# Attention: queries and keys of a head group projected once for both token tiles, from rounded high and low parts; other orders in the recurrent stage

**Trace summary.** One profiled execution on the slowest core, in us unless ns is written; L12 is line 12 of the kernel. 1 busy time (PEld: TensorE's weight loads), 2 busy tenths in 40 slices (PEclk: granted clock), 3 DMA queues, 4 the chain that ended last, 5 costly groups with the idle time before them and its releaser, 6 DMA issues. The chain is left out here.

```text
span 1250.6 us, 22581 instructions
## 1 busy us (share of the span) xinstructions
PE 1117.0 (89%) x7986; PEld 931.1 (74%) x7986; DVE 770.3 (62%) x2353; ACT 650.1 (52%) x1287; POOL 429.0 (34%) x475
## 2 busy tenths in 40 slices
PE   4899999996799999992999999999998369999996
PEld 3667777774699999991777777777776249999996
DVE  3577777773265646433578778778776436566534
ACT  2577777772243434431757657657664024454542
POOL 1355555553241411105354454454332235111101
PEclk9799999999699999995999999999999569999998
DMA  3200000001210000001000000000000111000000
GB/s 82 66 1 0 0 0 0 0 1 34 60 43 1 1 2 1 1 1 42 9 2 26 1 1 26 1 2 1 1 2 1 35 42 60 1 10 1 10 1 18
DMA packets 23626, 18.36 MB, mean 15 GB/s; under 512 B 3400, under 2 KB 22384, under 8 KB 23536
## 3 DMA queue, kind: packets, MB, share of 16 engines
q1 hardware_dynamic: 23536, 17.19, 4.6%
HBM read 16.13 MB, written 1.05 MB: 14 GB/s over the span
## 5 line engine op out<-in xcount | busy, mean ns | idle before, releaser
L625 DVE SCALAR_TENSOR_TENSOR tokens_a<-ps,gates,tokens_a 128x128 f32<-128x128 f32 x512 | 144.1, 344 | 213.6 <-PE ps L521 210.9
L313 POOL TENSOR_TENSOR probs<-probs,rden 128x1024 f32<-128x1024 f32 x64 | 121.3, 1895 | 145.1 <-DVE rden L291 145.1
L418 POOL TENSOR_TENSOR norm<-norm,neg_half 128x4 f32<-128x4 f32 x36 | 36.6, 1018 | 360.0 <-DVE norm L414 360.0
L551 ACT ACTIVATE tokens_b<-ps,cols 128x512 f32<-128x512 f32 x128 | 81.1, 684 | 124.9 <-PE ps L513 124.9
L551 ACT ACTIVATE f_hidden<-ps,cols 128x512 f32<-128x512 f32 x128 | 81.1, 684 | 100.3 <-PE ps L513 100.3
L521 PEld LDWEIGHTS ps<-f_W,f_hidden 128*128 128x128 f32 x1024 | 123.9, 191 | 5.4 <-ACT f_hidden L551 0.4
L521 PEld LDWEIGHTS ps<-e_W,tokens_b 128*128 128x128 f32 x1024 | 124.0, 192 | 5.0
L242 ACT ACTIVATE probs<-ps,nm 128x256 f32<-128x256 f32 x256 | 118.3, 481 | 13.3 <-DVE nm L285 13.3
L521 PE MATMUL ps<-f_W,f_hidden 128*128 128x128 f32 x1024 | 124.5, 275 | 0.0
L521 PE MATMUL ps<-e_W,tokens_b 128*128 128x128 f32 x1024 | 124.4, 275 | 0.0
L235 ACT COPY probsT<-ps 128x1024 f32<-128x1024 f32 x64 | 64.8, 1013 | 70.2 <-PE ps L207 70.1
(11 more groups left out here) (229 smaller groups left out, 2665.8 us busy)
## 6 DMA issues: line engine op xcount, KB each, us to landing
e_W<-in_L_ffn_w_dram SPq DMA_DIRECT2D x32, 128.0 KB, 2.3
f_W<-in_L_ffn_w_dram SPq DMA_DIRECT2D x32, 128.0 KB, 2.4
m_cw<-in_L_attn_conv_w_dram SPq DMA_DIRECT2D x4, 768.0 KB, 4.1
in_all<-in_L_attn_in_w_dram SPq DMA_DIRECT2D x1, 1288.0 KB, 7.2
x_all<-in_L_attn_X_dram SPq DMA_DIRECT2D x4, 256.0 KB, 3.6
out_dram<-x_all SPq DMA_DIRECT2D x4, 256.0 KB, 2.3
Wq<-in_L_attn_Wq_dram SPq DMA_DIRECT2D x1, 512.0 KB, 5.1
Wpost<-in_L_attn_Wpost_dram SPq DMA_DIRECT2D x4, 128.0 KB, 5.2
```

Of the source, the lines that this page charges most:

```text
L313: g.tensor_tensor(slot, slot, rden[:, j1 % 4, :].rearrange("p (w o) -> p w o", o=1).broadcast_to([P, W, 256]), ALU.mult).then_inc(s["n_rea ...
L551: last = a.activation(self.mem.hidden[:, k % 2, h, :], self.H[:, k % 2, h, :], self.func, bias=self.bias_of(n, h))
L625: last = v.scalar_tensor_tensor(out=acc[:, t, :], in0=self.Y[:, j % 2, t * P:(t + 1) * P], scalar=self.gates(of)[:, t, gate:gate + 1], in1 ...
```

**Timings so far.**

- median of 3 runs: 1255.43 us (1253.04 to 1256.14)
- the profiled execution: 1252.33 us, span 1250.6 us
- mean granted clock of TensorE: 0.944
- TensorE busy: 1117.0 us (89%)
- VectorE busy: 770.3 us (62%)
- ScalarE busy: 650.1 us (52%)
- GpSimd busy: 429.0 us (34%)

**Task.**

```python
def _L0_attn_ref(X, Wq, Wk, Wv, Wpost):            # X: 8 x 256 x 128, 16 heads in 4 groups, width 64
    Q = (X @ Wq).reshape(n, s, 4, 4, 64)
    K = (X @ Wk).reshape(n, s, 4, 64)
    V = (X @ Wv).reshape(n, s, 4, 64)
    raw = jnp.einsum('bsgwe,btge->bstgw', Q, K * scale)
    attn = jax.nn.softmax(raw, axis=2)
    A = jnp.einsum('bstgw,btge->bsgwe', attn, V).reshape(n, s, 1024)
    return X + A @ Wpost

x = x + _layernorm(_L0_attn_ref(_layernorm(x), ...))   # attention
x = x + _layernorm(_L0_ffn_ref(_layernorm(x), ...))    # 16 experts, the 4 best
x = x + _layernorm(_L1_attn_ref(_layernorm(x), ...))   # 4 layers: projection, convolution, recurrence over time
x = x + _layernorm(_L1_ffn_ref(_layernorm(x), ...))    # 8 experts, the 2 best
```

**Patch.** The normalised, transposed tokens and the weights of queries, keys and values are split into a rounded part (fp32r) and the remainder, and each projection is the sum of three fp32r products in the place of one fp32 product. Queries of a group are projected once for both of its token tiles (256 columns), behind the scores of the group's first tile; VectorE's copies of keys and queries move behind the reduction and the reciprocal. The first block works in quarters and makes the low parts on GpSimd; the weights are loaded in that block. Some buffers move: the raw weights lie in the probabilities' buffer until these are written, others beneath tiles that are first used later. In the recurrent stage ScalarE computes the B and C activation ahead of the next unit's normalisation, and VectorE has shift, mean square, statistics and residual in other places.

```diff
@@ attention, TensorE
-            def project(k, j, b):
-                g, st = j // 2, j % 2
-                wait(pe, s["ql_sb"], k)
-                for c in range(2):
-                    last = pe.matmul(Qp[:, c, :], w["Wq"][:, (g * 2 + c) * P:(g * 2 + c + 1) * P],
-                                     nT[:, bass.ds(b * 256 + st * P, P)], start=True, stop=True)
-                if st == 0:
-                    wait(pe, s["a_ready"], k - 5)
-                    last = pe.matmul(Kp, w["Wkk"][:, g, :, :].rearrange("p r e -> p (r e)"),
-                                     nT[:, bass.ds(b * 256, 256)], start=True, stop=True)
+            def project(n, g, b):
+                wait(pe, s["ql_sb"], n)
+                high, low = nTh[:, bass.ds(b * 256, 256)], nTl[:, bass.ds(b * 256, 256)]
+                for c in range(2):
+                    cols = slice((g * 2 + c) * P, (g * 2 + c + 1) * P)
+                    pe.matmul(Qp[:, c, :], w["Wqh"][:, cols], high, start=True, stop=False)
+                    pe.matmul(Qp[:, c, :], w["Wql"][:, cols], high, start=False, stop=False)
+                    pe.matmul(Qp[:, c, :], w["Wqh"][:, cols], low, start=False, stop=True)
+                kh, kl = (x[:, g, :, :].rearrange("p r e -> p (r e)") for x in (w["Wkh"], w["Wkl"]))
+                pe.matmul(Kp, kh, high, start=True, stop=False)
+                pe.matmul(Kp, kl, high, start=False, stop=False)
+                pe.matmul(Kp, kh, low, start=False, stop=True).then_inc(s["qk_mm"], 1)
...
-                    if ahead:
-                        project(*ahead)
+                    n, g, st = b * G + j // 2, j // 2, j % 2
+                    ahead = next_group(j, b) if st == 0 else None
...
                     last.then_inc(s["s_mm"], 1)
+                    if ahead:
+                        wait(pe, s["a_ready"], k - 4)
+                        project(*ahead)
...
-                    if now:
-                        if ahead and ahead[1] % 2 == 0:
-                            pe.wait_ge(s["k_sb"], keys(ahead[1], ahead[2]))
+                    if now and ahead:
+                        pe.wait_ge(s["k_sb"], 2 * ahead[0] + 2)
@@ attention, VectorE, in each step
-                    if ahead and ahead[1] % 2 == 0:
-                        copy_k(*ahead)
-                    if ahead:
-                        high_q(ahead[0], ahead[1])
                     v.wait_ge(s["s_mm"], k + 1)
...
                     v.reciprocal(rden[:, j1 % 4, :], den[:, j1 % 4, :]).then_inc(s["r_ready"], 1)
-                if ahead:
+                if ahead and j % 2 == 0:
+                    copy_k(ahead[0], ahead[1])
+                    high_q(ahead[0], ahead[1])
+                if ahead and j % 2 == 1:
                     low_q(ahead[0], ahead[1])
@@ first block: GpSimd, and the product on TensorE
+            def low(q):
+                g.wait_ge(s["nT_sb"], q + 1)
+                g.wait_ge(s["high_sb"], q + 1)
+                g.tensor_tensor(nTl[:, group(q)], nT[:, q % 2, :], nTh[:, group(q)].bitcast(F32), ALU.subtract).then_inc(s["low_sb"], 1)
+            root(0)
+            root(1)
+            g.wait_ge(s["wv_high"], 1)
+            g.tensor_tensor(w["Wvl"][:], w["Wv"], w["Wvh"][:].bitcast(F32), ALU.subtract).then_inc(s["wv_low"], 1)
+            root(2)
+            low(0)
+            root(3)
+            low(1)
...
+            g.tensor_tensor(flat(w["Wkl"][:]), flat(w["Wkk"]), flat(w["Wkh"][:]).bitcast(F32), ALU.subtract).then_inc(s["wk_low"], 1)
+            low(2)
...
+            g.tensor_tensor(w["Wql"][:], w["Wq"], w["Wqh"][:].bitcast(F32), ALU.subtract).then_inc(s["wq_low"], 1)
+            low(3)
...
+                    pe.matmul(results[:, at:at + 256], nTh[:, tile], w["Wvh"][:], start=True, stop=False)
+                    pe.matmul(results[:, at:at + 256], nTh[:, tile], w["Wvl"][:], start=False, stop=False)
+                    last = pe.matmul(results[:, at:at + 256], nTl[:, tile], w["Wvh"][:], start=False, stop=True)
@@ recurrent stage, ScalarE
+                    if p == 0 and exists(U):
+                        silu(U, BC)
                     if p == 0 and exists(U + 1):
                         normalise(U + 1)
                     if p == 0 and exists(U):
-                        silu(U, BC)
                         silu(U, X0)
@@ recurrent stage, VectorE
+                    if p == 0 and exists(U + 1):
+                        shift(U + 1)
                     if p == 1 and exists(U):
                         decays_split(U)
                     if M >= 0:
                         begin(g, M, p)
-                    if p == 0 and exists(U + 1):
-                        shift(U + 1)
                     if p == 0 and exists(U):
                         softplus(U)
-                    if g >= 1:
-                        mean_square(g - 1)
                     if M >= 0:
                         weights(g)
                     if g >= 1:
-                        residual(g - 1)
+                        mean_square(g - 1)
                     if p == 1 and exists(U + 2):
                         statistics(U + 2)
+                    if g >= 1:
+                        residual(g - 1)
```

More of the change, by code:

```diff
@@ L47, in __init__, with beneath @@
         self.nc, self.ctx, self.tensors, self.sems = nc, ctx, ctx, None
+    def beneath(self, *tiles):
+        with ExitStack() as short:
+            return [short.enter_context(self.nc.sbuf_tensor(name, shape, dt)) for name, shape, dt in tiles]
     def phase(self):
@@ L66, in sem, with attention @@
         return self.sems[-1]
[L69 to L94, removed]
+def attention(nc, mem, x_all, w, weight_loads, later_loads):
     NB, TPB = 8, 2
@@ L101, in attention @@
     ps = mem.ps
-    nT = mem.big_a[:, 0:NT * P]
+    nTh, nTl = mem.nTh, mem.nTl
     AT = mem.heads_out[:].rearrange("p (c t) -> p c t", c=8)
@@ L105, in attention @@
     ident = mem.ident
-    normalised_transposes(nc, mem, "a0", x_all, nT, mem.tokens_a, G * E, [w["Wv"][:]], w["attn_in"], w["attn_in_n"],
-                          to=mem.big_c, x_in=mem.x_in)
+    normalise_and_project_values(nc, mem, x_all, w, weight_loads)
     STEPS = G * TPB
@@ L116, in attention @@
     Kp = ps[:, 6, 256:512]
-    Qp = ps[:, 7, 0:256].rearrange("p (c s) -> p c s", c=2)
+    Qp = ps[:, 7, :].rearrange("p (c s) -> p c s", c=2)
     Q, K = mem.Q, mem.K
@@ L150, in steps, with next_group @@
                 emit(back, None)
-        def following(k, j, b):
-            if j + 1 < STEPS:
-                return k + 1, j + 1, b
+        def next_group(j, b):
+            if j + 2 < STEPS:
+                return b * G + j // 2 + 1, j // 2 + 1, b
             if isinstance(b, int) and b == NB - 1:
                 return None
-            return k + 1, 0, b + 1
-        def keys(j, b):
-            return b * (2 * G) + (j // 2 + 1) * 2
+            return b * G + G, 0, b + 1
         @block.tensor
         def _(pe):
-            def project(k, j, b):
-                g, st = j // 2, j % 2
-                wait(pe, s["ql_sb"], k)
+            def project(n, g, b):
+                wait(pe, s["ql_sb"], n)
+                high, low = nTh[:, bass.ds(b * 256, 256)], nTl[:, bass.ds(b * 256, 256)]
                 for c in range(2):
-                    last = pe.matmul(Qp[:, c, :], w["Wq"][:, (g * 2 + c) * P:(g * 2 + c + 1) * P],
-                                     nT[:, bass.ds(b * 256 + st * P, P)], start=True, stop=True)
-                if st == 0:
-                    wait(pe, s["a_ready"], k - 5)
-                    last = pe.matmul(Kp, w["Wkk"][:, g, :, :].rearrange("p r e -> p (r e)"),
-                                     nT[:, bass.ds(b * 256, 256)], start=True, stop=True)
-                last.then_inc(s["qk_mm"], 1)
+                    cols = slice((g * 2 + c) * P, (g * 2 + c + 1) * P)
[6 more added lines that the diff above has]
+                pe.matmul(Kp, kh, low, start=False, stop=True).then_inc(s["qk_mm"], 1)
             def emit(back, here):
@@ L183, in emit @@
                     k, j, b = now
-                    ahead = following(k, j, b)
-                    if ahead:
-                        project(*ahead)
-                    pe.wait_ge(s["q_sb"], k + 1)
-                    pe.wait_ge(s["ql_sb"], k + 1)
-                    pe.wait_ge(s["k_sb"], keys(j, b))
+                    n, g, st = b * G + j // 2, j // 2, j % 2
+                    ahead = next_group(j, b) if st == 0 else None
+                    pe.wait_ge(s["q_sb"], n + 1)
+                    pe.wait_ge(s["ql_sb"], n + 1)
+                    pe.wait_ge(s["k_sb"], 2 * n + 2)
                     wait(pe, s["p_ready"], k - 1)
@@ L194, in emit @@
                         scores = S[:, j % 2, 2 * (h % 2) + c, :]
-                        qh, ql = (x[o:o + 64, j % 2, c, :] for x in (Q, Ql))
-                        kh, kl = (x[o:o + 64, (j // 2) % 2, :] for x in (K, Kl))
```

(159 more changed lines are left out.)

**Outcome.** Faster: a run takes 2.5% less time than it did.

The changed kernel takes 1223.06 us (median of 4 runs, 1222.16 to 1223.7) against 1255.18 us before: ratio 0.9746, 95% interval 0.9729 to 0.9763, or 32 us less.

What follows compares the result with a forecast made beforehand. The prediction took attention's TensorE as nearly full and tied to VectorE, and TensorE as nearly always busy in the recurrent stage. From 1255.4 us, attention -15, first block +2 and recurrent stage -3 gave 1239 us, range 1226 to 1250.

Steps and rivals of the forecast that it cites:

- the loop of the attention stage: Attention loop: walking it with the profiled durations gives 7.4 us a head group, 0.48 us less, 15 us over 32 groups.
- the term for the recurrent stage: Recurrent stage: TensorE nearly always busy, its 5.7 us wait for B and C copies may shrink; 3 us less, uncertain.
- the sum: Whole kernel: 1255.4 less 15 (attention), plus 2 (first block), less 3 (recurrent stage), giving 1239 us.
- the counter-effect: Recurrent stage: the normalisation moves behind the B and C copies on the same engine; no size of its own.
- Its reasons: Attention loop: nine products give TensorE back 0.9 us a group, and two waits of 0.39 us should mostly go.
- the same 0.48 us: Attention: saving per head group from walking the loop, applied to all 32 groups for 15 us.
- The first block was expected to cost 2 us: Stage ahead of attention: low parts on GpSimd, four roots instead of two, three products for one; about 2 us more.

**Why the prediction was wrong.**

The prediction said 1239 us, 16 us less, and 1226 us at the least; it was 1223.06 us, 32 us less. The direction and the loop of the attention stage were right. What failed first was the term for the recurrent stage. By the spans, which fell by 29.9 us, the recurrent stage gave 10 us more than the sum had, attention 3 us more and the first block 2 us more, and the rest of the program took 1 us back.

**The recurrent stage: 3 us were expected, 13.2 us came, and this is the main miss.** The prediction held that TensorE is nearly always busy there, so that new orders of other engines could give little, and it looked at ScalarE's order. The cause is one exchange on VectorE. Before, the weights of a pair stood behind the mean square of the pair before, which waits for TensorE's output product, 2.27 us in the second pair of each unit, 34.6 us in all between 600 and 960 us. VectorE worked without a gap after that, so the delay went through to the scan (the running sum of the decays) that begins the next pair. With the exchange VectorE waits 1.37 us in that stretch (0.55 us for the exponential, 0.82 us for GpSimd's root) instead of 2.27 us, and the scan starts 1.96 us behind the pair's first matmul instead of 2.73 us. ScalarE's exponentials, normalisation and activations follow the scan, and TensorE's next transposes follow these, 7.76 us behind the scan with and without the exchange. The kernel before with only the weights moved ahead of the mean square took 1238.84 us against 1253.88 us on the same chip, 15 us less (ratio 0.9885, interval 0.9865 to 0.9906), where all the new orders together gave 12 us (1241.57 us). Thirteen of the pairs that begin a unit went from 12.66 to 11.89 us and from 12.86 to 12.09 us. The busy share of TensorE hid this, 190.9 of 200 us between 600 and 800 us: a 512-column product is listed with 0.40 us where the next can follow after 0.23 us, so short gaps do not show, and nowhere in TensorE's own waits does the mean square appear. The row to read was the wait of VectorE's mean square for TensorE, with the work that stood behind it.

**ScalarE's order brought nothing.** The prediction counted its B and C activation ahead of the normalisation as a possible gain, since TensorE waited 5.7 us for the C activation. Alone it made the kernel slower: 1259.22 us against 1253.88 us (ratio 1.0043, interval 1.0026 to 1.006). TensorE's wait for the C activation was replaced by one for the normalised tokens, 6.3 us in thirteen waits: both stand ahead of the transposes on ScalarE, and the later of the two ends 10.49 us behind a unit's first matmul instead of 10.34 us. This accounts for about 2 us of the 5 us; 1.3 us lie in the last pairs of the stage and 1.9 us behind it, unexplained. The prediction named the counter-effect but gave it too little weight.

**The attention loop was sized rightly in its middle: 7.4 us a group forecast, 7.44 us measured, from 7.88 us.** Its reasons hold by half. The nine products take TensorE 1.17 us a group, where the old projections held it for about 2.0 us (0.65, 0.70 and 0.63 us from start to start): 0.8 us back, where 0.9 us were forecast. This time counts in full: with eight more products in each group, 0.95 us of TensorE, the group took 0.95 us more (8.39 us) and the kernel 1253.36 us, 30 us more than the changed kernel. The removed waits for the low part of the queries, 0.39 us each and two a group, were more than paid back by the new order, which with about TensorE's old load is 0.5 us a group slower than the old one; the visible part is a wait of 0.21 us for the low part of the keys.

**The start of attention was sized as its middle.** All 32 groups were counted at the same 0.48 us. From the first projection to the first maximum of the fourth group, run for the most part at a granted clock of one half before (0.50 and 0.56 in 30 to 40 and 40 to 50 us), it took 32.1 us before and 26.2 us after: 5.9 us less, where three groups at 0.48 us make 1.4 us. Before, TensorE waited 1.7 us for the low part of the queries ahead of a projection there, four times up to 44 us, as it depended on the step's reduction. Yet with eight more products in each group the same stretch took 31.0 us, so the new order without that wait gave 1.1 us and the shorter projections 4.8 us. The granted clock also came back sooner, 0.71 and 0.95 in the same two stretches (0.77 and 0.71 with the eight products); how much of the 5.9 us follows from that no run separates. The 28 groups behind it gave 12.2 us, 0.44 us each, and the end nothing, together 18.1 us instead of 15.

**The first block was expected to cost 2 us and cost 0.1 us.** That it ends so near the forecast is luck: two terms were off and cancelled. The block's own work grew by 5.05 us (22.69 us from the first statistics to the last copy, 17.64 us before), more than twice the forecast. But the block no longer stands behind the issuing of all weight loads, and its statistics start at 3.88 us instead of 8.82 us, 4.94 us sooner, a term that the sum did not have. The roots by quarters of the tokens bring the first transposes forward by another 2.1 us, to 7.92 us from 14.94 us.

**What the change left behind.** VectorE's shift, a small operation that the next unit's normalisation needs, was moved ahead of the scan and meets GpSimd's splitting of the next layer's weights in six units. Timelines of the changed kernel, VectorE and GpSimd:

```profile
728.34 0.98 DVE L1471 SCALAR_TENSOR_TENSOR m_shift<-m_mv,m_rstd 128x4 f32<-128x4 f32 x1
729.24 2.28 DVE L1379 TENSOR_TENSOR_SCAN m_M<-ps,limit 128x1024 f32<-128x1024 f32 x1
```

```profile
727.89 1.40 POOL L1519 TENSOR_TENSOR m_Wl<-m_cw,m_Wh 128x384 fp32r<-128x384 f32 x1
```

A shift of four columns lasts 0.98 us instead of 0.16 us, to 729.32 us, where GpSimd's subtraction ends (729.29 us), and the scan stands behind it. The Trainium skill, page "SBUF — State Buffer", section "SBUF: two separate sides", says that VectorE and GpSimd share a port pair as an exclusive lock, which a VectorE operation with two SBUF inputs needs when GpSimd reads SBUF. The trace agrees, with 0.98 against 0.16 us. With the shift put back behind the scan it lasted 0.15 to 0.16 us everywhere, the six long pairs fell from 12.57 to 11.7 us, and the kernel took 1215.73 us, ratio to the kernel before 0.9696 (0.9668 to 0.9723) against 0.9746 (0.9729 to 0.9763) with the shift moved. In the kernel before, VectorE's gating product (`m_y`, also of two SBUF inputs) lasted 0.89 us instead of 0.69 us in the six units with weight splitting, beside a GpSimd operation, and the pairs that follow are the six of 12.86 us instead of 12.66 us; this fits the same cause, but no run changed it alone.

Open: all new orders together gave 12 us (1241.57 us), the exchange alone 15 us (1238.84 us; the intervals of the two overlap). The shift and ScalarE's order explain a part of that difference; the statistics ahead of the residual were not tried alone. Nor was the attention change run without the orders, so its 18 us stand on the two traces and on the difference of 32 and 12 us.

**What to carry to other kernels.**

Where one engine is nearly full, look at what the others do in program order behind a wait on it: a small operation that waits for the full engine (here a 0.15 us mean square waiting 2.3 us) delays all that follows on its own engine, and the exchange of two operations can be worth nearly as much as a rewritten stage (here 15 us, beside some 18 us for attention). Before a step is counted as longer work, look at when it can start. Price the fill of a pipeline apart from its middle, above all when it runs at the lower clock. Before a short operation on VectorE is moved, see what GpSimd runs at its new place.

**What the runs showed of the hardware that was not expected.**

An fp32r product of 128x128 weights and 256 columns costs TensorE 0.12 us when such products follow one another (eight in 0.95 us), at a granted clock of 1.00, though each is listed with 0.28 us; the estimate from 512 columns had been 0.13 us. The nine of a group took 1.17 us. A VectorE operation on 4 columns with two SBUF inputs was held for 0.82 us by a GpSimd subtraction of 384 columns that had started before it.
